# Four reorderings in a fused state-space and feed-forward layer: diagonals, statistics, loads, and the first down product

## The diff under test

Four things change. The 68 diagonal blocks of the taps are made by GpSimd in 17 multiplies of four blocks, in place of two small VectorE operations beside each block of in_proj. In stage one ScalarE takes the next tile's statistics, inverse deviation and normalisation six steps later in tile two and two steps later in tile three (tile one stays three steps late), and in tile two VectorE scales the turned activations one quantisation step earlier. At the start of stage two the second unit's small loads are issued ahead of out_proj's turned load, one of them after its first quarter. In stage three the first down product stands after slice 5 of the next block in place of slice 2.

```diff
         LAG = 5
+        LATE = [0, 3, 6, 2]
...
-                late = 3 if t == 1 else 0
+                late = LATE[t] if t < 4 else 0
                 for i in range(NCT):
                     st = i - late
...
                                      wrn[p % 2][0:rows, :], None, ALU.mult).then_inc(w_scaled)
-                for c in range(2 * p, min(2 * p + 2, NCT * 4)):
-                    i = vector.tensor_scalar_mul(cdiag[:, c * 128:(c + 1) * 128], identb[:],
-                                                 convw[:, c:c + 1])
-                if p == NFT - 1:
-                    i.then_inc(cd_ok)
...
                     for k in range(5):
                         quant_step(nt, k)
-                    turned_scale(nt)
+                        if k == (3 if t == 2 else 4):
+                            turned_scale(nt)
...
-                    tensor.wait_ge(cd_ok, 1)
+                    tensor.wait_ge(cd_ok, NCT)
...
+            gpsimd.wait_ge(c_ld, 10 * 16)
+            for c in range(NCT):
+                gpsimd.tensor_mul(
+                    cdiag[:, c * 512:(c + 1) * 512].rearrange("p (k n) -> p k n", k=4),
+                    identb[:].unsqueeze(1).broadcast_to([128, 4, 128]),
+                    convw[:, 4 * c:4 * c + 4].unsqueeze(2).broadcast_to([128, 4, 128])
+                ).then_inc(cd_ok)
...
-        def load_unit(sync, n):
+        def load_small(sync, n, rows=True):
...
-            load_rows(sync, 2 * n)
+            if rows:
+                load_rows(sync, 2 * n)
...
+        def load_large(sync, n):
...
+        def load_unit(sync, n):
+            load_small(sync, n)
+            load_large(sync, n)
...
         def p2_sync(sync):
+            load_small(sync, 1, rows=False)
             for q in range(4):
+                if q == 1:
+                    load_rows(sync, 2)
                 sync.dma_start_transpose(
                     out=wot[:].rearrange("p (h o) -> p h o", h=H)[:, 4 * q:4 * q + 4, :],
                     in_=wo_s[:, q * 512:(q + 1) * 512]).then_inc(wt_ld, 16)
-            for n in range(1, 32):
+            load_large(sync, 1)
+            for n in range(2, 32):
...
+        def down_at(m):
+            return 5 if m == 1 else 2
...
-                if c == 2 and m >= 1:
+                if m >= 1 and c == down_at(m):
...
-                if g % NI == 2 and m >= 1:
+                if m >= 1 and g % NI == down_at(m):
```

More of the change, by code:

```diff
@@ L1156, in load_unit @@
                                      in_=xc_r[t, DI:DI + 64, cols]).then_inc(bj_ld[b], 16)
+        def load_large(sync, n):
+            t, b = n // 2, n % 2
+            ml = 2 * n - 3
+            cols = slice((n % 2) * 256, (n % 2) * 256 + 256)
             if n == 1:
```

## What the kernel has to compute

```python
xn = layernorm(x)
# mamba branch, on layernorm(xn)
zxbcdt = einsum(layernorm(xn), l2norm(in_proj_w)) * 1024 ** -0.5   # 4240 columns
z, xBC, dt = split(zxbcdt)
xBC = silu(causal_conv4(xBC))               # depthwise over 2176 channels
x, B, C = split(xBC)                        # 16 heads of 128, state 64
y = chunk_scan(x, softplus(dt + dt_bias), -exp(A_log), B, C) + D * x
g = rmsnorm(y * silu(z))
a = einsum(g, l2norm(out_proj_w))
# feed-forward branch, on xn; fp4 = blockwise quantise and dequantise
h = silu(fp4(xn) @ fp4(w_gate).T) * (fp4(xn) @ fp4(w_up).T)
out = x_in + a + fp4(h) @ fp4(w_down).T
```

## Baseline

| | |
|---|---|
| time, median of 3 runs | 4028.61 us (4016.16 to 4763.23) |
| profiled execution, time | 4021.14 us |
| profiled execution, span | 4019.6 us (cores 3997.7 to 4019.6) |
| TensorE matmul busy | 3816.4 us (95%) |
| VectorE busy | 2873.9 us (71%) |
| ScalarE busy | 1503.4 us (37%) |
| GpSimd busy | 829.2 us (21%) |
| mean granted TensorE clock | 0.981 to 0.984 of full speed |

### Its profile

One profiled execution on the slowest core, in us unless ns is written; L12 is line 12 of the kernel. 1 busy time (PEld: TensorE's weight loads), 2 busy tenths in 40 slices (PEclk: granted clock), 3 DMA queues, 4 the chain that ended last, 5 costly groups with the idle time before them and its releaser, 6 DMA issues.

```text
span 4019.6 us, 74829 instructions; the slowest of 8 cores (3997.7 to 4019.6 us)
## 1 busy us (share of the span) xinstructions
PE 3816.4 (95%) x21624; PEld 1946.4 (48%) x22040; DVE 2873.9 (71%) x5817; ACT 1503.4 (37%) x3054; POOL 829.2 (21%) x1086
## 2 busy tenths in 40 slices
PE   4889999999999798999997999999999999999997
PEld 2334444444444465666663444444444444444443
DVE  6559978978876675777774667676767676767675
ACT  5657677676775454555551111111111111111110
POOL 0222423433433221212121111111111111111110
PEclk9899999999999899999998999999999999999999
DMA  6676656656654889666668333333333333333331
GB/s 179 211 253 180 188 161 173 181 161 180 171 157 145 161 160 202 162 165 155 162 154 183 88 84 99 83 100 87 96 88 88 84 96 91 92 96 88 97 76 51
DMA packets 687772, 545.39 MB, mean 136 GB/s; under 512 B 578720, under 2 KB 588240, under 8 KB 681104
## 3 DMA queue, kind: packets, MB, share of 16 engines
q1 hardware_dynamic: 621136, 334.01, 36.3%
q0 software_dynamic: 66240, 206.56, 15.2%
HBM read 227.67 MB, written 176.95 MB: 101 GB/s over the span
## 4 chain that ended last, share of the span: by engine, by line
PE 86%; SPq 5%; DMA 3%; issue 2%; DVE 2%; ACT 1%; ACTq 0%; DVEq 0%; POOL 0%; POOLq 0%
PE pm L894 19%; PE p_d L1730 15%; PE p_g L1708 15%; PE p_u L1716 15%; PE po L1470 10%; PE pc L921 5%; DMA wbuf<-out_proj_w 2%; PE pg L1463 2%; PE p_y L1429 1%; PE p_y L1427 1%; PE p_y L1433 1%; PE pst L1450 1%; SPq L1608 1%; SPq L1649 1%; SPq L1612 1%
## 5 line engine op out<-in xcount | busy, mean ns | idle before, releaser
L894 PE MATMUL pm<-xhT,wnt 128*128 128x512 bf16 x4152 | 957.8, 381 | 4.0 <-issue 0.4
L1744 ACT ACTIVATE gs<-p_g 128x512 f32<-128x512 f32 (+1 forms) x384 | 215.6, 561 | 1625.9 <-PE p_g L1708 1591.4
L1716 PE MATMUL p_u<-wu,xq 128*128 128x512 bf16 (+1 forms) x3008 | 666.8, 362 | 10.6 <-DVE hb L1754 7.2
L1708 PE MATMUL p_g<-wg,xq 128*128 128x512 bf16 (+1 forms) x3024 | 666.5, 361 | 3.5 <-DMA wu<-s_wu 0.9
L894 PEld LDWEIGHTS pm<-xhT,wnt 128*128 128x128 bf16 x4224 | 413.9, 98 | 500.1 <-issue 9.7
L1730 PE MATMUL p_d<-wd,hqT 128*128 128x512 bf16 x2752 | 619.2, 381 | 27.3 <-DMA hqT<-hq 23.8
L1470 PE MATMUL po<-wot,g 128*128 128x512 bf16 x2042 | 472.3, 379 | 3.3
L1716 PEld LDWEIGHTS p_u<-wu,xq 128*128 128x128 bf16 x3072 | 300.8, 98 | 316.3 <-issue 9.6
L1708 PEld LDWEIGHTS p_g<-wg,xq 128*128 128x128 bf16 x3072 | 300.7, 98 | 309.9 <-issue 2.7
L1730 PEld LDWEIGHTS p_d<-wd,hqT 128*128 128x128 bf16 x2816 | 276.4, 98 | 359.9 <-issue 31.0
L1754 DVE TENSOR_TENSOR hb<-p_u,gs 128x512 f32<-128x512 f32 (+1 forms) x384 | 247.2, 644 | 216.9 <-PE p_u L1716 215.7
(11 more groups left out here) (157 smaller groups left out, 4973.7 us busy)
## 6 DMA issues: line engine op xcount, KB each, us to landing
s_xc<-xst POOLq DMA_DIRECT2D x272, 128.0 KB, 2.8
s_siluz<-zst POOLq DMA_DIRECT2D x256, 128.0 KB, 2.9
zl<-s_siluz SPq DMA_DIRECT2D x32, 1024.0 KB, 7.4
s_part<-pstg POOLq DMA_DIRECT2D x64, 512.0 KB, 5.4
ptb<-s_part POOLq DMA_DIRECT2D x64, 512.0 KB, 4.0
ub<-u POOLq DMA_DIRECT2D x64, 512.0 KB, 4.9
out<-ptb POOLq DMA_DIRECT2D x64, 512.0 KB, 2.9
ubuf<-u SPq DMA_DIRECT2D x15, 2048.0 KB, 11.2
```

Source lines behind the costliest of these rows:

```text
L894: i = tensor.matmul(pm[n % 4][:], wnt[:, k * F + f0: k * F + f0 + 128], xhT[t % 2][:, k * TILE:(k + 1) * TILE], start=(k == 0), stop=(k == ...
L1708: i = tensor.matmul(p_g[g % 2][:, 0:i1 - i0], x[:, k * TILE + xo: k * TILE + xo + 128], wgt_v[c][:, k, :], start=(k == 0), stop=(k == KD - 1))
L1716: i = tensor.matmul(p_u[g % 2][:, 0:i1 - i0], x[:, k * TILE + xo: k * TILE + xo + 128], wut_v[c][:, k, :], start=(k == 0), stop=(k == KD - 1))
L1744: scalar.activation(gs[g % 3][:, 0:i1 - i0], p_g[g % 2][:, 0:i1 - i0], AF.Silu).then_inc(gs_ok)
```

## Timing with the edit

The kernel now needs 0.9% more time.

| | before | after |
|---|---|---|
| time, median of 4 runs | 4032.01 us (4016.16 to 4763.23) | 4207.86 us (4060.17 to 4560.54) |
| profiled execution, time | 4021.14 us | 4060.17 us |
| profiled execution, span | 4019.6 us (cores 3997.7 to 4019.6) | 4058.3 us (cores 4011.6 to 4058.3) |
| TensorE matmul busy, slowest core | 3816.4 us | 3886.5 us |

Two of the four runs after, and one of before, had a whole die at a lower TensorE clock; without them the ratio after to before is 1.009, 95% interval 1.0048 to 1.0131. The change made the kernel slower by 0.9%, some 36 us, where 25 us of gain had been forecast. TensorE's busy times do not compare directly: the trace before has 21624 matmul records, the trace after 22040.

The account below looks back on a forecast made before the run. TensorE was taken as the bound, busy 3816.4 of 4019.6 us. Gains of 7 + 12 + 1 + 8 = 28 us, less some microseconds for later shifts, took 4028.6 to about 4003 us, range 3980 to 4024.

Parts of the forecast that it names:

- the premise: TensorE's work is unchanged, so the change can only fill its waits, and it touches four of them.
- only some microseconds: Deduction from the 28 us sum of gains, for whatever shifts later in the kernel.
- The convolution's wait in tile two: Tile two: the 18.8 us wait goes once ScalarE's result is asked for six steps later; 12 us gained net.
- the 7 us allowed: Next tile: quantisation starts later and delays its turned activations by some 7 us, even with scaling one step earlier.
- The weight pass: In_proj's preparation: TensorE waits 70.4 us for scaled weights; half of the diagonals' 14.0 us on VectorE credited, 7 us.
- The scan's start: TensorE's 13.1 us wait for the second unit's rows, queued behind out_proj's load: 0 to 2 us gained, say 1.
- The first down product: Its 15.3 us wait: about 10 us of gate and up work comes first, VectorE's blocked buffers hold some back; 8 us.
- The way named for a slower end: GpSimd delays VectorE in the weight pass; late tile-three activations and out_proj load outweigh filled waits: about 4045 us.

## Review

### Why the prediction was wrong

The forecast was 4003 us (range 3980 to 4024), from four waits filled. Measured was a ratio of 1.009 (1.0048 to 1.0131), 0.9% slower. The larger piece of that is a granted clock of 0.81 on four cores, which cost them about 30 us and which later runs of the same kernel didn't show. The smaller one, 0.27% or 11 us, is what the change itself does, because VectorE's lag in tile two was passed on to the next tile and not taken away. So the premise failed that the change could only fill waits of TensorE: it moved them and made new ones, for which the sum allowed only some microseconds. The forecast fails without the clock too: with all eight cores at full clock the whole change took 4032 to 4053 us in five later runs.

**What comes with the change: about 11 us, most of it from ScalarE's later statistics.** In ten later runs of the whole change the cores at full clock took 4025.9 us against 4015.1 before (ratio 1.0027, 1.0005 to 1.005). With the later statistics alone they took 8.8 us more, with GpSimd's diagonals alone 4.4 us more, with both 15.8 us more; without the later statistics the rest of the change cost 2.0 us. The loads and the later down product gave 5.0 us back on top of both, but without the diagonals or without the later statistics they came to between 2.4 us of gain and 1.2 us of loss, so their share is not settled. TensorE's waits, averaged over the cores, rose by 12.1 us in the whole change.

**The clock: about 30 us in the first measurement.** In each of the two runs after that make the ratio, four cores had a mean clock near 0.970, and in the profiled one they took 4050.6 us against 4021.0 on the four others. Over the first 560 us they lost 77 us to the granted clock (one minus the clock, times the time, in steps of 5 us) against 33 on the others, and TensorE waited 18 us less on them, as fits slower matmuls that leave VectorE more time; 44 - 18 = 26 us. The ten later runs of the same kernel had no such cores, nor had the runs of any part of the change. What brought the stretches on stays open. That they need something beside this kernel is shown by the ten runs; that the kernel has no share in them is not, since the kernel before had none in its profiled execution of the first measurement. The later runs were on two chips, and on which chip the first measurement ran isn't known, so chip and hour remain possible causes.

Point by point:

- **The convolution's wait in tile two: 12 us of gain expected, 5.6 us of loss in the waits.** The wait did go as foreseen (waits from 140 to 345 us fell from 18.6 to 6.7 us, of which 5.3 us are for the next tile's activations, near the 7 us allowed). What failed was the step that the later quantisation costs next to nothing beyond these activations: all that shifts later was put at some microseconds. The sums were made late by VectorE's list, and TensorE's wait was that lag showing once. Telling ScalarE to come later doesn't shorten VectorE's list; with the later statistics alone it made VectorE on core 2 stand 8.3 us, and VectorE reached the next tile's sums, after 37 us of work without a gap, 3.3 us later than before. TensorE, no longer held in tile two, came there early: ScalarE waited 12.7 us for the sums and TensorE 11.8. On average over the cores the waits between 345 and 560 us rose from 1.2 to 18.7 us. One wait of some 18 us became three, on average 5.3 us for activations, 13.4 for what hangs on the sums and 5.2 for the turned decay. That VectorE's list and not ScalarE's place in the order sets the second wait is read from the trace; no run here takes VectorE's weight steps out of tile two. The spans lost more than these waits: 8.8 to 11.5 us with the later statistics against 5.6 to 8.3 us in the waits of tiles zero to five. The rest is not located.
- **The weight pass: 7 us of gain expected, about 5 us of loss.** Halving the 14.0 us that the diagonals cost VectorE was still too much, and the price of GpSimd's multiplies to VectorE stood at nothing in the sum. With GpSimd's diagonals alone VectorE's wait for ScalarE's norms grew from 14.7 to 23.6 us, and eight scalings of tile zero's activations, which ran beside GpSimd's multiplies, took about 1.1 us each in place of 0.4. TensorE's wait that spans these scalings grew from 3.1 to 8.4 us, and its waits in the pass from 71.2 to 76.1 us: the loss is that one wait. That VectorE's freed time bought nothing, because the pass is paced by the chain over ScalarE, VectorE and TensorE for a block, is read from the trace.
- **The scan's start: 1 us of gain expected, about 3 us of loss.** The argument that both loads are needed in one chunk and share the queue was right: the wait for the rows of 11.8 to 14.9 us on the eight cores became one of 13.6 to 17.9 us for out_proj. Waits there were 30.8 to 31.0 us in the three later profiles with the new order of loads, against 26.2 to 28.1 us in the four without it. The product of the squares, which needs no out_proj, stands behind the wait for it.
- **The first down product: 8 us of gain expected, 6 to 7 us measured in the waits.** Waits at the feed-forward start fell from 25.3 to 18.0 us when the loads and the down product were added to the two other parts, by 6.2 us on top of the diagonals alone and by 7.1 us on top of the later statistics alone. On average over the cores the 15.6 us wait shrank to 1.2 us, and as foreseen VectorE's blocked buffers took some back: waits for its product with the gate rose from 9.6 to 16.8 us. VectorE's own wait for the turning transfers that free its buffers was as long before: 22.1 us in the kernel before, 24.5 us now.
- **The way named for a slower end held in its parts and missed the largest.** The text named GpSimd's multiplies delaying VectorE, late activations in tile three and the later out_proj load, and gave 4045 us. All three happened, each with 3 to 5 us of waits. The 17 us more of waits in tiles three to five were in no term, since each term was taken at the place of its wait and none was followed into the next tile. It also lacked the lower clock, so that 4045 us lies near the 4060 and 4064 us of the two runs in the ratio is in part luck.

### What to carry to other kernels

A wait that one engine's ordered list causes can't be filled by asking for its result later: follow that list to the next result that somebody needs, and look whether it has slack there; here VectorE was busy without a gap for 37 us ahead of it. Before work is moved off an engine, look at what its idle time in that stretch waits for and whether the engine that takes the work over slows the first one's instructions. When a kernel is measured slower, look first at the clock of every core, and compare cores at equal clock across many runs before a part of the change is blamed.

### What the runs showed of the hardware

- GpSimd's multiplies and VectorE's bf16 scalings slow each other. On core 7 the eight scalings of 128x512 took a median of 404 ns before and 1125 ns beside GpSimd's multiplies, in the view of the tile of turned activations. The multiplies took 1028 ns ahead of the scalings and 1082 ns beside them (medians, core 6 with the diagonals alone). The Trainium skill, "SBUF — State Buffer", section "SBUF: two separate sides", says that the two engines share a pair of ports which one instruction holds to its end while the other is blocked, and that VectorE takes part when it runs in a two-port mode or has two SBUF inputs. The trace agrees with the lock, at about one multiply's time per scaling; in which mode the scalings ran no run here shows.

```profile
L731 DVE TENSOR_SCALAR xhT<-xhT,xwcol,xbcol x8: 996/1125/1126, 33.9 to 41.1; 128x512 bf16<-128x512 bf16 x8
```

- Beside full speed (2.4 GHz) and half (1.2 GHz) the granted clock had a third lasting level in the first profile after: 0.81 on two cores of each die, for about 160 us each time, at the same times, while the two other cores of each die had 1.00. In it 16 matmuls took about 4.4 us (core 7 at 200 us) in place of 3.6 (core 2 at 187 us). The Trainium skill, "TensorE: Matmul & The Clock Gate", Part 1, tells of a limiter at 13/16 of the clock that takes a whole die and holds while the load lasts. The level agrees; the trace differs in that two cores of a die had it and two had not, and that it ended at 215 and 517 us with TensorE busy.
